# Layer norm in place in a PSUM bank, and norms split with PSUM operands

## The diff under test

The four instructions of the layer norm leave their place behind `maximum(1)` and stand directly behind the variance's term, ahead of `maximum(3)`. They work in place in the variance's half of the bank, with the centred values multiplied in as a step of its own; the half is free for `mix` only when the norm is done. The norms' inverse root, the keys' Newton result and the rest of the split lie in the other half of that bank; the parts of the split are written as bf16 straight into `three`, and TensorE turns them by a bf16 matmul with the identity. The queries' scale is written by its Newton step, without a copy. The second residual comes before `products(3)`.

```diff
@@ -1047,13 +1047,9 @@
         kT = sb("kT", [P, 8, WIN + PAIR])
         n2 = sb("n2", [P, 2, PAIR])
         nrm = sb("nrm", [P, 4, HEADS])
-        rn0 = sb("rn0", [P, 4, HEADS])
+        lnn = sb("lnn", [P, 4, HEADS])
         rnh = sb("rnh", [P, 4, HEADS])
-        rn = sb("rn", [P, 4, HEADS])
-        hi = sb("hi", [P, 2, HEADS], BF16)
-        mid = sb("mid", [P, 2, HEADS], BF16)
-        rest = sb("rest", [P, 2, HEADS])
-        three = sb("three", [P, 2, 8, HEADS])
+        three = sb("three", [P, 2, 8, HEADS], BF16)
         rkb = sb("rkb", [P, PAIR], BF16)
         rqs = sb("rqs", [P, 2, QH, 4])
         mx = sb("mx", [P, 4, 2 * QH])
@@ -1069,7 +1065,6 @@
         xc = sb("xc", [P, PAIR])
         xsq = sb("xsq", [P, PAIR])
         rs0 = sb("rs0", [P, PAIR])
-        rsh = sb("rsh", [P, PAIR])
         gl = sb("gl", [P, 3, PAIR])
         hid = sb("hid", [P, 3, PAIR])
 
@@ -1091,7 +1086,7 @@
                 ("centre", 3), ("out", 5), ("parts", 1), ("variance", 3), ("mix", 2),
         )
         TAKEN = {
-                "mix": "x1", "centre": "xc", "variance": "rsv", "parts": "rkb", "out": "x2",
+                "mix": "x1", "centre": "xc", "variance": "xn", "parts": "rkb", "out": "x2",
         }
         BANK = {use: p_r[i % 3] for i, (use, _) in enumerate(RING)}
         SWAP = [(x + 16) % 32 for x in range(32)]
@@ -1113,7 +1108,7 @@
             "cleared", "cast", "cast2", "xs", "tabq", "tabk", "xg", "kcarry", "scored", "y", "x1",
             "cx", "xc", "xsq", "var", "lnv", "rs0", "rsv", "rsh", "xr", "xn1", "xn", "f0", "f1", "f2", "gl01",
             "gl2", "hid2", "hid", "out", "rqs", "ok", "n2", "n2c", "nturned", "nrm", "lnn", "rn0", "rna", "rnh",
-            "rn", "hi", "rest", "mid", "three", "kturned", "rkb",
+            "rnk", "hi", "rest", "mid", "three", "kturned", "rkb",
             *(f"{k}{j}" for k in ("rk", "kt", "o") for j in range(4)),
             *(f"unit{u}" for u in range(8)), *(f"read{u}" for u in range(8)), *(f"sin{u}" for u in range(8)), *(f"sq{u}" for u in range(8)),
             *(f"add{u}" for u in range(8)), *(f"v{k}" for k in range(4)), *(f"vk{k}" for k in range(4)),
@@ -1144,6 +1139,10 @@
             name, k = use_in_front(TURNS, 1, use, m)
             if name:
                 pe.wait_ge(S[TAKEN[name]], k + 1 + (PPL if name == "out" else 0) + FIRST)
+
+        rn0 = p_c[:, 0, 0:4 * HEADS].rearrange("p (a h) -> p a h", a=4)
+        rnk = p_c[:, 0, 4 * HEADS:6 * HEADS].rearrange("p (t h) -> p t h", t=2)
+        rest = p_c[:, 0, 6 * HEADS:8 * HEADS].rearrange("p (t h) -> p t h", t=2)
 
         def col(m):
             return m % PPL * PAIR + m % PPL // PPB
@@ -1370,8 +1369,9 @@
                     pe.wait_ge(S["three"], m + 1 + FIRST)
                     sums_free(pe, "parts", m)
                     for t in range(2):
-                        mm = nc.tensor.transpose(p_c[:, 0, t * P:(t + 1) * P],
-                                                 three[:, t, :, :].rearrange("p a h -> p (a h)"), ident[:, :])
+                        mm = nc.tensor.matmul(p_c[:, 0, t * P:(t + 1) * P],
+                                              three[:, t, :, :].rearrange("p a h -> p (a h)"), identb[:, :],
+                                              start=True, stop=True)
                     mm.then_inc(S["kturned"], 1)
 
                 def spread(k, m):
@@ -1574,10 +1574,10 @@
 
                 def norm_root(m):
                     act.wait_ge(S["nrm"], m + 1 + FIRST)
-                    act.wait_ge(S["rn"], m + FIRST)
-                    nc.scalar.activation(rn0[:, :, :], nrm[:, :, :], ACT.Ln).then_inc(S["lnn"], 1)
+                    nc.scalar.activation(lnn[:, :, :], nrm[:, :, :], ACT.Ln).then_inc(S["lnn"], 1)
+                    sums_free(act, "parts", m)
                     act.wait_ge(S["lnn"], m + 1 + FIRST)
-                    nc.scalar.activation(rn0[:, :, :], rn0[:, :, :], ACT.Exp, scale=-0.5).then_inc(S["rn0"], 1)
+                    nc.scalar.activation(rn0, lnn[:, :, :], ACT.Exp, scale=-0.5).then_inc(S["rn0"], 1)
 
                 def square_x(m):
                     act.wait_ge(S["xc"], m + 1 + FIRST)
@@ -1585,7 +1585,6 @@
 
                 def var_root(m):
                     act.wait_ge(S["var"], m + 1 + FIRST)
-                    act.wait_ge(S["xn1"], m + FIRST)
                     nc.scalar.activation(rs0[:, :], p_c[:, 1, :], ACT.Ln, bias=eps[:, 0:1]).then_inc(S["lnv"], 1)
                     act.wait_ge(S["lnv"], m + 1 + FIRST)
                     nc.scalar.activation(rs0[:, :], rs0[:, :], ACT.Exp, scale=-0.5).then_inc(S["rs0"], 1)
@@ -1739,57 +1738,60 @@
                     dve.wait_ge(S["xn"], m + FIRST)
                     nc.vector.tensor_copy(xc[:, :], p_c[:, 1, :]).then_inc(S["xc"], 1)
 
-                def var_term(m):
+                def layer_norm(m):
                     dve.wait_ge(S["xsq"], m + 1 + FIRST)
                     dve.wait_ge(S["rs0"], m + 1 + FIRST)
-                    nc.vector.scalar_tensor_tensor(rsh[:, :], p_c[:, 1, :], eps[:, 0:1], rs0[:, :], ALU.add,
+                    v = p_c[:, 1, :]
+                    nc.vector.scalar_tensor_tensor(v, v, eps[:, 0:1], rs0[:, :], ALU.add,
                                                    ALU.mult).then_inc(S["rsv"], 1)
-
-                def layer_norm(m):
-                    nc.vector.tensor_tensor(xc[:, :], xc[:, :], rs0[:, :], ALU.mult).then_inc(S["xr"], 1)
                     dve.wait_ge(S["rsv"], m + 1 + FIRST)
-                    nc.vector.scalar_tensor_tensor(rsh[:, :], rsh[:, :], -0.5, rs0[:, :], ALU.mult,
+                    nc.vector.scalar_tensor_tensor(v, v, -0.5, rs0[:, :], ALU.mult,
                                                    ALU.mult).then_inc(S["rsh"], 1)
+                    dve.wait_ge(S["rsh"], m + 1 + FIRST)
+                    nc.vector.scalar_tensor_tensor(v, v, 1.5, rs0[:, :], ALU.add,
+                                                   ALU.mult).then_inc(S["xr"], 1)
                     dve.wait_ge(S["xr"], m + 1 + FIRST)
-                    dve.wait_ge(S["rsh"], m + 1 + FIRST)
-                    nc.vector.scalar_tensor_tensor(xc[:, :], rsh[:, :], 1.5, xc[:, :], ALU.add,
-                                                   ALU.mult).then_inc(S["xn1"], 1)
+                    nc.vector.tensor_tensor(v, v, xc[:, :], ALU.mult).then_inc(S["xn1"], 1)
                     dve.wait_ge(S["xn1"], m + 1 + FIRST)
                     dve.wait_ge(S["f2"], m + FIRST)
                     dve.wait_ge(S["vecn"], m // PPL * 16 + 16)
-                    nc.vector.tensor_scalar(xo[:, :], xc[:, :], vecn[:, 0:1], vecn[:, 1:2], ALU.mult,
+                    nc.vector.tensor_scalar(xo[:, :], v, vecn[:, 0:1], vecn[:, 1:2], ALU.mult,
                                             ALU.add).then_inc(S["xn"], 1)
 
                 def norm_floor(m):
                     dve.wait_ge(S["nturned"], m + 1 + FIRST)
-                    dve.wait_ge(S["rn0"], m + FIRST)
                     src = BANK["turned"][:, :, :].rearrange("p a (t c r) -> p (a t) c r", t=2, c=QH)[:, :, :, 0:4]
                     nc.vector.tensor_scalar(nrm[:, :, :].rearrange("p a (c r) -> p a c r", c=QH), src, 1e-24, None,
                                             ALU.max).then_inc(S["nrm"], 1)
 
                 def norm_newton(m):
                     dve.wait_ge(S["rn0"], m + 1 + FIRST)
-                    nc.vector.tensor_tensor(rnh[:, :, :], nrm[:, :, :], rn0[:, :, :], ALU.mult).then_inc(S["rna"], 1)
+                    nc.vector.tensor_tensor(rnh[:, :, :], nrm[:, :, :], rn0, ALU.mult).then_inc(S["rna"], 1)
                     dve.wait_ge(S["rna"], m + 1 + FIRST)
-                    nc.vector.scalar_tensor_tensor(rnh[:, :, :], rnh[:, :, :], -0.5, rn0[:, :, :], ALU.mult,
+                    nc.vector.scalar_tensor_tensor(rnh[:, :, :], rnh[:, :, :], -0.5, rn0, ALU.mult,
                                                    ALU.mult).then_inc(S["rnh"], 1)
                     dve.wait_ge(S["rnh"], m + 1 + FIRST)
-                    nc.vector.scalar_tensor_tensor(rn[:, :, :], rnh[:, :, :], 1.5, rn0[:, :, :], ALU.add,
-                                                   ALU.mult).then_inc(S["rn"], 1)
+                    nc.vector.scalar_tensor_tensor(rnk, rnh[:, 2:4, :], 1.5, rn0[:, 2:4, :], ALU.add,
+                                                   ALU.mult).then_inc(S["rnk"], 1)
+
+                def query_scale(m):
+                    dve.wait_ge(S["ex2"], m + FIRST)
+                    nc.vector.scalar_tensor_tensor(rqs[:, :, :, :].rearrange("p t c r -> p t (c r)"),
+                                                   rnh[:, 0:2, :], 1.5, rn0[:, 0:2, :], ALU.add,
+                                                   ALU.mult).then_inc(S["rqs"], 1)
 
                 def split_norms(m):
 
-                    dve.wait_ge(S["rn"], m + 1 + FIRST)
-                    nc.vector.tensor_copy(hi[:, :, :], rn[:, 2:4, :]).then_inc(S["hi"], 1)
```

(29 more changed lines are left out.)

## The program it belongs to

```python
q = l2norm(q) * qs                 # 16 heads of 64, norm over the head
k = l2norm(k) * ksc
# rotary tables on q and k; attention in windows of 32 with the window before
x = attn_layer(shift_tokens(x), ...) + x
# feed-forward:
mu = x.mean(-1, keepdims=True)
var = ((x - mu) ** 2).mean(-1, keepdims=True)
xn = (x - mu) / jnp.sqrt(var + 1e-05) * g + bln
a, gate = jnp.split(xn @ W1 + b1, 2, -1)
x = a * gelu(gate) @ W2 + b2 + x
```

## Where the time went without the edit

| what | value |
|---|---|
| median of 3 runs | 5872.63 us |
| profiled execution, its own time | 5863.98 us |
| profiled execution, span | 5862.2 us |
| PE busy | 4926.6 us (84%) |
| DVE busy | 4495.5 us (77%) |
| ACT busy | 3552.5 us (61%) |
| POOL busy | 2732.6 us (47%) |

### One profiled run, no edit

How to read it: one execution, slowest core, us unless ns; L and a number is a source line. 1 busy time by engine, 2 the same in 40 slices (tenths; PEclk the granted TensorE clock), 3 DMA queues, 4 the chain that set the end, 5 groups by cost and what they waited for, 6 DMA issues and landing times. The chain is left out here.

```text
span 5862.2 us, 231052 instructions
## 1 busy us (share of the span) xinstructions
PE 4926.6 (84%) x94976; PEld 3059.6 (52%) x95234; DVE 4495.5 (77%) x9185; ACT 3552.5 (61%) x9917; POOL 2732.6 (47%) x2368
## 2 busy tenths in 40 slices
PE   5888888765777757899999999999999999999996
PEld 2222222222333325666666666666666666666663
DVE  5777777566655656788888888888888888888884
ACT  1455555432444435677777777777777777777774
POOL 0000000001000016777777777777777777777772
PEclk9999999887999978999999999999999999999997
DMA  4001010012111110111111111011111111111010
GB/s 120 12 12 17 12 17 12 34 55 57 18 20 23 19 46 24 30 29 36 38 30 28 35 37 32 27 36 38 30 29 36 38 30 29 36 38 28 28 28 29
DMA packets 89273, 186.23 MB, mean 32 GB/s; under 512 B 19159, under 2 KB 45719, under 8 KB 88471
## 3 DMA queue, kind: packets, MB, share of 16 engines
q1 hardware_dynamic: 84188, 182.96, 11.8%
q10 hardware_dynamic: 4896, 0.84, 0.1%
HBM read 54.15 MB, written 27.26 MB: 14 GB/s over the span
## 5 line engine op out<-in xcount | busy, mean ns | idle before, releaser
L371 DVE TENSOR_REDUCE a_mpart<-a_pr 128x1 f32<-128x512 f32 (+2 forms) x1904 | 1105.3, 629 | 482.0 <-PE a_pr L456 274.2
L612 ACT ACTIVATE a_probs<-a_ps 128x1024 f32<-128x1024 f32 (+3 forms) x896 | 802.1, 932 | 910.6 <-PE a_ps L474 440.8
L1563 ACT ACTIVATE w_probs<-w_pa,w_nm,w_rqs 128x64 f32<-128x64 f32 x3072 | 1218.3, 449 | 0.0
L1563 ACT ACTIVATION_READ_ACCUMULATOR w_probs<-w_pa,w_nm,w_rqs 128x1 f32 x3072 | 768.9, 250 | 0.0
L474 PE MATMUL a_ps<-a_QS,a_KS 128*128 128x512 bf16 (+3 forms) x1719 | 501.2, 374 | 277.1 <-ACT a_probs L612 153.5
L1556 ACT ACTIVATE w_sq<-w_pr 128x512 f32<-128x512 f32 x768 | 457.5, 609 | 431.5 <-DVE w_sinb L1702 430.4
L456 PE MATMUL a_pr<-a_KS,a_QS 128*128 128x512 bf16 (+3 forms) x1815 | 608.3, 380 | 92.3 <-DMA a_QS<-a_norows 78.4
L338 POOL COPY a_V<-a_vals 128x288 f32 (+1 forms) x32 | 14.3, 455 | 1437.8 <-PE a_po L492 1437.7
L1268 POOL TENSOR_TENSOR w_sinb<-w_sinb,w_tabk 128x512 f32<-128x512 f32 x384 | 489.0, 1274 | 355.2 <-DVE w_sinb L1702 355.2
L1268 POOL TENSOR_TENSOR w_sinb<-w_sinb,w_tabq 128x512 f32<-128x512 f32 x384 | 524.1, 1365 | 152.7 <-DVE w_sinb L1702 152.7
L1702 DVE STREAM_SHUFFLE w_sinb<-w_pr 128x512 f32<-128x512 f32 x768 | 564.2, 735 | 0.0
(11 more groups left out here) (223 smaller groups left out, 9888.7 us busy)
## 6 DMA issues: line engine op xcount, KB each, us to landing
w_Vp<-w_V SPq DMA_DIRECT2D x192, 384.0 KB, 3.5
w_Vp<-w_V SPq DMA_DIRECT2D x192, 128.0 KB, 3.4
a_QS<-q_parts SPq DMA_DIRECT2D x34, 384.0 KB
a_KS<-k_parts SPq DMA_DIRECT2D x34, 384.0 KB
q_parts<-a1p_part SPq DMA_DIRECT2D x48, 128.0 KB, 1.8
k_parts<-a1p_part SPq DMA_DIRECT2D x48, 128.0 KB, 1.8
q_parts<-a2p_part SPq DMA_DIRECT2D x48, 128.0 KB, 1.8
k_parts<-a2p_part SPq DMA_DIRECT2D x48, 128.0 KB, 1.8
```

The costliest lines, as they stand in the source:

```text
L371: nc.vector.reduce_max(mpart[:, h, qt, kc:kc + 1], p_r[:, at["chunk", k] % 3, 0:width], AX_X).then_inc(max_read, 1)
L612: nc.scalar.activation(probs[:, s % 2, 2 * pair:2 * pair + 2, c0:CH], p_s[:, pair, :, c0:CH], ACT.Exp, scale=SM_SCALE).then_inc(exped, 1)
L1563: op = nc.scalar.activation(probs[:, g, t, c, :], s_of(g)[:, t, c, :], ACT.Exp, bias=nm[:, g, t, c:c + 1], scale=scale_of(g)[:, t, c:c + 1 ...
```

## Measured

The changed kernel takes 5690.65 us (median of 4 runs, 5689.56 to 5698.58) against 5875.2 us before (4 runs).

A forecast was written before the change was run, and what follows sets the result against it. The prediction took a ring of waits through VectorE, ScalarE and TensorE, no single engine, to bound the local layers. Its terms summed to -0.1 us a turn, about -12 us in 96 turns: 5860 us, range 5805 to 5915.

The forecast's parts named there:

- TensorE's wait for the residual: Local layers, behind the old norm instructions: removing this wait would only turn it into a wait for ScalarE, so no gain.
- The sum on the ring: Chain of waits that sets a local-layer turn: all effects together -0.1 us a turn, about -12 us in 96 turns.
- The layer norm ahead of the first maximum: VectorE, after the scores: four more instructions, about 2.0 us against 1.01 us of idle time, add 1.0 us a turn.
- The wait for the split: TensorE's 0.61 us wait each turn for VectorE's split was to go, as the split comes earlier.
- bf16 matmuls and short waits: Two float32 transposes becoming bf16 matmuls save 0.2 us a turn; short waits on VectorE, some 0.3 us, go.
- most of it was off the ring: VectorE does about 3 us less per turn, mostly off the ring: old norm instructions stood under ScalarE's full stretch.

## Afterwards

### Why the prediction was wrong

The forecast was 5860 us in a range of 5805 to 5915; 5690.65 us was measured. The direction was right and the size off by a factor of 15, and even the direction came mostly from a cause that the forecast didn't have.

**The main cause.** The gain of 185 us is mainly TensorE's clock. Before, TensorE idled 2.0 us in every turn of the local layers, waiting for VectorE's residual ahead of the centring. In 60 of 85 steady turns its granted clock was then at 1.2 GHz for a stretch, and such a turn took 37.2 us or more in place of 35.5 us. The change takes the layer norm out from in front of the residual, the wait goes, and no turn has half clock. Of 172 us gained in those 85 turns, 107 us are 85 times the difference of 36.75 us (mean turn before) and 35.49 us (a turn before without half clock). Two useless matmuls in that wait, and nothing else, made the old kernel 116 us faster (5757.85 us); useless work that brings the wait back made the new one 52 us slower.

**The step that failed.** The prediction said that TensorE's wait for the residual "is only turned into a wait for ScalarE", and priced it at zero. Half of that holds: in the kernel after, TensorE waits 1.0 us in each turn for a square of ScalarE, and its clock doesn't fall there. The price was wrong: nearly all of the 107 us above come from slow matmuls right behind the old wait. The prediction had read one turn of the timeline, and that turn was one of the 25 in 85 without slow matmuls: 35.5 us, in a kernel whose local layers take 3505 us for 95 turns, 36.9 each (the first and last turns, which are longer, included). The division would have shown it. So would the granted clock over all these turns, 0.97, or the next turn.

**The sum on the ring** (the chain of waits that sets a turn: scores, VectorE's maximum, ScalarE's exponentials and squares, TensorE's unit behind the last square, the next scores) was right in the terms that it had and too small in total, as it lacked one: -0.1 us a turn forecast (its terms add up to -0.11 us, 11 us in 96 turns, where it gave 12), -0.77 us measured between turns without half clock (35.50 to 34.73 us), 65 us in 85 turns. Term by term, in such turns:

- The layer norm ahead of the first maximum: 1.0 us forecast, 0.79 us measured at the first exponential. About right.
- The wait for the split: 0.61 us forecast to go, 0.77 us measured, from the end of the square to the turning of the parts. About right.
- bf16 matmuls and short waits: 0.5 us forecast to go, 0.44 us measured, from the turning to the spread. Right.
- Missed: ScalarE's copy of a V projection that TensorE made late because the centring was late. 0.58 us less from the first exponential to the square behind that copy, of which 0.22 us is lost again on ScalarE by the end of the next square. Moving that projection ahead of the centring in the old kernel shortened its turns without half clock by 0.57 us.

**What held.** VectorE lost 3.2 us of work a turn where about 3 us were forecast, and most of it was off the ring. The Newton step of the layer norm took 0.43 us with an operand in PSUM where it took 1.45 us with only SBUF operands. The PSUM operands are what makes the new place affordable: with SBUF operands in the same place the kernel takes 5847.65 us, and the first exponential starts 1.86 us later than in the kernel after.

**What the change is worth in parts.** The norms' Newton step, split and bf16 parts alone take the kernel to 5648.31 us, the layer norm's part alone to 5703.16 us, both together to 5690.65 us. Each alone removes most of the half clock and the wait for the split, so the gains don't add, and the layer norm's place then costs 0.79 us up to the first exponential. The fastest kernel that was run leaves the layer norm alone and fills the wait ahead of the centring with the V projection, turns the parts ahead of the unit that waits, and puts the awaited square ahead of the gelus: 5548.35 us.

**Left open.** With the norms' part alone TensorE still idles 1.9 us ahead of the centring in every turn, yet only 6 of 85 turns had half clock, at 34.2 us a turn. With a useless copy on ScalarE added, 25 had it, at 34.5 us a turn; the copy lengthened the turn and TensorE's wait for a square of ScalarE by 0.3 us each, and which of the two counts isn't shown. So the length of the idle stretch alone doesn't decide how often the clock falls, and what else does stays open. Forecasting how many turns are hit is not possible from these runs.

### What to carry to other kernels

Before reading one turn of a loop as the loop, divide the stretch by the number of turns: if the quotient is 1 us longer than the turn that was read, the missing time is somewhere in the others. A wait of TensorE that looks like slack has a second price when the matmuls behind it come out slow in some turns and are on the ring; look at the granted clock of the stretch right behind it, and fill it with useful work before anything is made faster. And when a chain is moved onto the ring, what counts there is its length beside a busy GpSimd: the layer norm took 2.6 us with PSUM operands and 4.8 us with SBUF operands in the same place.

### What the runs showed of the hardware

- A wait of TensorE of 2.0 us between full stretches, once in a turn, was enough for its clock to be granted at 1.2 GHz for a stretch in 60 turns of 85; in one of them the centring took 1.09 us in place of 0.67 us and the projection 1.91 us in place of 1.02 us. With that wait filled by useless matmuls, 4 turns of 85 had half clock, none of them behind the centring. The Trainium skill, "TensorE: Matmul & The Clock Gate", section "HAM oscillation — how this bites in real kernels", tells of a loop whose idle time brings the half clock back in every round. The trace agrees in kind, though that loop waits longer in each round than the 2.0 us that did it here, and here not every turn was hit.
- A stretch at half clock costs what lies on the ring: 1.7 us a turn in the kernel before, 1.4 us in the kernel after with useless work ahead of the residual, and nothing in 15 turns of the kernel with SBUF operands in the new place, which take 36.6 to 36.7 us like its other turns.
- The record of the granted clock and the slow matmuls coincide in time: the stretch from 3658.40 to 3661.70 us of the kernel before is recorded at 0.50, and the slow matmuls start at 3658.28 us.
- A VectorE instruction with two SBUF inputs that starts while a GpSimd instruction runs waits for it, and ends 0.28 us behind its end: 418 ns at the shortest, 1485 ns as a rule, for 128x256 f32. With one input in PSUM it took 432 to 433 ns, though in 93 of 96 cases a GpSimd instruction was running when it started. The Trainium skill, "SBUF — State Buffer", section "🔬 SBUF: two separate sides", says that the two engines share a pair of ports that one of them holds for a whole instruction, and names a VectorE instruction with two SBUF inputs against a GpSimd one that reads SBUF as a case; the trace agrees.
- ScalarE's recorded durations rise through a stretch without waits (the same exponential from 0.40 to 0.62 us at an unchanged distance of 0.38 us) and fall back after a wait. In the kernel before they fall from 0.52 to 0.41 us at the copy of the V projection that TensorE had only just made, and the timeline shows no idle time there; with that projection ahead of the centring they go on rising, from 0.52 to 0.55 us.
